# Gathers in runs of three, each run behind the landing of the run before it

**Profile.** How to read it: one execution, slowest core, us unless ns; L and a number is a source line. 1 busy time by engine, 2 the same in 40 slices (tenths; PEclk the granted TensorE clock), 3 DMA queues, 4 the chain that set the end, 5 groups by cost and what they waited for, 6 DMA issues and landing times.

```text
span 658.4 us, 11435 instructions
## 1 busy us (share of the span) xinstructions
PE 636.8 (97%) x4928; PEld 198.3 (30%) x4928; DVE 536.1 (81%) x513; ACT 241.5 (37%) x181; POOL 404.0 (61%) x423
## 2 busy tenths in 40 slices
PE   3889999999999999999999999999999999999998
PEld 1332322323323333233322323322222222222243
DVE  5998999999879796979679989877787888878800
ACT  3656878778335465555134346000000000000002
POOL 5777677776766676676667667666666666550000
PEclk9999999999999999999999999999999999999999
DMA  7933303022223112102220202002212202001000
GB/s 281 344 91 93 93 14 93 13 51 79 71 60 82 24 45 61 44 13 61 61 62 14 60 12 62 14 12 60 61 22 52 62 12 61 12 11 49 1 0 1
DMA packets 26963, 38.08 MB, mean 58 GB/s; under 512 B 9552, under 2 KB 16352, under 8 KB 26784
## 3 DMA queue, kind: packets, MB, share of 16 engines
q1 hardware_dynamic: 13568, 30.49, 14.1%
q0 software_dynamic: 13312, 6.84, 7.0%
q10 hardware_dynamic: 32, 0.01, 0.0%
HBM read 22.36 MB, written 0.01 MB: 34 GB/s over the span
## 4 chain that ended last, share of the span: by engine, by line
PE 92%; DVE 2%; DMA 2%; ACT 2%; issue 1%; SPq 1%; DVEq 0%
PE tps L729 33%; PE zps L751 29%; PE mlp_ps L802 16%; PE mlp_ps L782 10%; PE tps L802 4%; DVE prods L707 1%; DMA ids<-in_hot_ids 1%; DVE hot L650 1%; DMA eT<-eT 1%; SPq L463 0%; PE zps L738 0%; ACT parts L553 0%; ACT hot L564 0%; ACT hot L561 0%; ACT eT L572 0%
## 5 line engine op out<-in xcount | busy, mean ns | idle before, releaser
L707 DVE TENSOR_TENSOR prods<-tps,eT 128x1024 f32<-128x1024 f32 x400 | 468.4, 1217 | 83.5 <-PE tps L729 78.8
L514 POOL DMA_INDIRECT rows<-in_table,idx x416 | 403.3, 970 | 185.2 <-DVE prods L707 92.0
L729 PE MATMUL tps<-eT,weights 32*128 32x512 f32 x1600 | 239.2, 640 | 3.1 <-ACT eT L579 2.2
L751 PE MATMUL zps<-prods,select 128*32 128x512 f32 x1600 | 202.7, 601 | 1.4 <-DVE prods L707 0.5
L729 PEld LDWEIGHTS tps<-eT,weights 32*128 32x128 f32 x1600 | 70.1, 182 | 129.2 <-DVE prods L707 84.6
L782 PE MATMUL mlp_ps<-hot,parts 128*32 128x512 bf16 x1344 | 94.2, 390 | 14.2 <-ACT parts L553 10.4
L561 ACT ACTIVATE hot<-ids,minus_code 128x2048 bf16<-128x2048 int16 x47 | 93.8, 1995 | 27.1 <-PE mlp_ps L782 26.8
L564 ACT ACTIVATE hot<-hot,ones 128x2048 bf16<-128x2048 bf16 x47 | 94.1, 2002 | 1.5
L802 PE MATMUL mlp_ps<-zs,w1s 128*128 128x512 f32 x182 | 88.3, 613 | 0.0
L751 PEld LDWEIGHTS zps<-prods,select 128*32 128x32 f32 x1600 | 36.9, 108 | 147.9 <-DVE prods L707 82.1
L530 ACT ACTIVATE zs<-zps 128x512 f32<-128x512 f32 x28 | 16.7, 597 | 137.0 <-PE zps L751 137.0
(11 more groups left out here) (29 smaller groups left out, 49.2 us busy)
## 6 DMA issues: line engine op xcount, KB each, us to landing
eT<-eT SPq DMA_DIRECT2D x38, 192.0 KB
ids<-in_hot_ids SPq DMA_DIRECT2D x14, 512.0 KB, 4.1
rows<-in_table,idx POOLq DMA_INDIRECT x416
eT<-eT SPq DMA_DIRECT2D x38, 128.0 KB
eT<-eT SPq DMA_DIRECT2D x38, 64.0 KB
zs<-in_hot_table SPq DMA_DIRECT2D x4, 512.0 KB, 9.1
w1s<-in_w SPq DMA_DIRECT2D x1, 1792.0 KB
weights<-in_wt SPq DMA_DIRECT2D x1, 960.0 KB
```

The costliest lines, as they stand in the source:

```text
L514: pool.indirect_dma_start(rows[:, k % ROW_SLOTS, m * EMB:(m + 1) * EMB], None, table, bass.IndirectOffsetOnAxis(ap=idx[:, g, t, m:m + 1], ...
L707: dve.tensor_tensor(prods[:, at % PROD_SLOTS, 2 * half:2 * half + 2, :], tps[:, (2 * at + half) % PAIR_BANKS, :, :], tiles, ALU.mult).then ...
L729: last = pe.matmul(tps[:, (2 * at + half) % PAIR_BANKS, bank, :], weights[part, n, :], eT[part, slot_of(t, g), :], start=True, stop=True)
L751: last = pe.matmul(zps[EMB * r:EMB * (r + 1), :], select[:, off:off + EMB], prods[:, at % PROD_SLOTS, bank, :], start=kt < KT - 1 and slot ...
```

**Starting point.**

| what | value |
| --- | --- |
| time, median of three | 657.43 us |
| the profiled execution: time, span | 660.15 us, 658.4 us |
| TensorE busy | 636.8 us, 97% |
| VectorE busy | 536.1 us, 81% |
| GpSimd busy | 404.0 us, 61% |
| ScalarE busy | 241.5 us, 37% |
| DMA of GpSimd's queue (software_dynamic) | 13312 packets, 6.84 MB, 7.0% of 16 engines |
| chain that ended last, by engine | PE 92%, DVE 2%, DMA 2%, ACT 2% |
| granted TensorE clock | 1.00 |

**Reference program.**

```python
e = jnp.stack([tbl_0[ids[:, 0]], ..., tbl_39[ids[:, 39]]], axis=1)   # (2048, 40, 32), float32
I, J = np.triu_indices(40, k=1)                                      # 780 pairs of fields
z = jnp.einsum('bke,kef,bkf->bk', e[:, I, :], W, e[:, J, :])         # one bilinear form per pair
h = jnp.concatenate([z, dense_ctx], axis=1)                          # (2048, 796)
h = jnp.maximum(h @ W_top1 + b_top1, 0.0)                            # 512
h = jnp.maximum(h @ W_top2 + b_top2, 0.0)                            # 256
y = h @ W_top3                                                       # (2048, 1)
```

**Modification.** The marks of the plan are looked at only before the gathers 0, 3, 6, 9, 12 and 14 of a group. Before each of these, except the very first of the kernel, GpSimd also waits until the gather issued just before it has landed. `landed` gives the semaphore of that gather's slot and the count it has when all gathers up to it have landed.

```diff
-PARTS_AT = list(range(GATHERS))
+PARTS_AT = [0, 3, 6, 9, 12, 14]
...
+def landed(k, m):
+
+    i = k * GATHERS + m - 1
+    return i // GATHERS % ROW_SLOTS, 16 * (i // GATHERS // ROW_SLOTS * GATHERS + i % GATHERS + 1)
...
                 for m in range(GATHERS):
                     if m in PARTS_AT:
-
+                        if k + m > 0:
+                            slot, count = landed(k, m)
+                            pool.wait_ge(rows_gathered[slot], count)
                         if GATHERS_DUE[k * GATHERS + m] < 0:
                             wait(pool, hot_used, units_due(k, m))
                         else:
                             wait(pool, multiplied, halves_due(k, m))
```

**Outcome.**

| | before | after |
| --- | --- | --- |
| time, median (range), ten runs each | 657.47 us (656.74 to 657.77) | 866.34 us (856.91 to 871.57) |
| the profiled execution: time, span | 660.15 us, 658.4 us | 860.61 us, 858.8 us |
| TensorE busy | 636.8 us, 97% | 697.7 us, 81% |
| VectorE busy | 536.1 us, 81% | 536.9 us, 63% |
| GpSimd busy | 404.0 us, 61% | 399.2 us, 46% |

What follows compares the result with a forecast made beforehand. GpSimd's gathers were to bound the kernel: 16 x 0.97 + 10 x 0.30 + 6 x 1.55 = 27.8 us per group, 26 groups from about 5 us, then 62 us behind them: 790 us, range about 743 to about 860 us.

Steps and rivals of the forecast that it cites:

- The slack of about 2.7 us per group: In GpSimd's gathers before the change: a group takes about 22.6 us, 16 gathers in a row 19.9 us, the rest waits for marks.
- 1.55 us from the end of a gather to the start of the next run: On GpSimd at each landing wait: estimated gap with landing, completion signal and next start, in place of 0.30 us.
- 723 us for 26 groups: GpSimd's whole chain of gathers after the change, at 27.8 us per group.
- 62.0 us of work behind the last transpose: At the kernel's end: work that can't begin earlier, 658.4 - 596.4 us, added after the last group is there.
- TensorE and VectorE wait for each group: Across all groups: the 6 us lead is used up at once, gathers become the bound and both engines wait.
- The bounds, about 743 us for a gap of 1.25 us and about 860 us for one of 2.0 us: Whole kernel time if the landing wait between two runs of gathers is shorter or longer than estimated.
- 728: Time in us at which the last group was forecast to be there, from a start at about 5 us.

**Why the prediction had the right side and too small a size.**

The main cause is what was forecast: GpSimd has to wait for the landing of a gather six times per group, and its chain of gathers, which had been barely ahead of its use, becomes the bound. With those waits taken out and the marks left as the change has them the kernel took 657.96 us, like the kernel before (657.89 us beside it); with the marks taken out and the waits left, 860.38 us; with landing waits at the same places that each ask for a landing one run older, 657.91 us. So all of the 209 us hang on waiting for the newest landing. How long GpSimd stands there is the step that was mis-sized: 1.97 us on average and not 1.55 us.

- **The slack of about 2.7 us per group.** Right in kind, and 2.2 us in size: the 2.7 us took a gather at 0.94 us, its length near the end, where the mean is 0.97 us. The total of the sum doesn't use it. A group's six run starts cost 6 x (1.97 - 0.30) = 10.0 us more than bare gaps, and the group grew by 7.8 us, from 22.5 to 30.3 us: the other 2.2 us were taken from the waits for marks that stood there before. With three landing waits per group in place of six the kernel took 743.3 us in its one execution; a cost without slack, half of the loss, would have been 762 us.
- **1.55 us from the end of a gather to the start of the next run (a run is the two or three gathers between two landing waits).** This is the step that failed. It measured 1.97 us on average over 155 run starts. The sum had 723 us for 26 groups and they took 787.8 us; the run starts alone account for 64 of these 65 us (305.6 us in place of 241.8 us). GpSimd's busy time was some 5 us less than forecast and the gaps inside the runs 6 us more.
- **Why 1.97.** The estimate was near the smallest gap that occurs (1.52 us), since it was built from one gather at the quiet end of the trace, where no other transfer was running, and a completion time that was guessed. Three things lie on top of it. Outside the first group, the starts other than that of a group have a median of 1.69 and a mean of 1.83 us: 35 us in 125 gaps over 1.55 us. In 83 of these neither SyncE's queue nor the instruction queue (q8 of the page, 39 packets in all) moved a packet in the 3 us from the start of the gather waited for; they have a mean of 1.67 us and none is over 1.85 us, which makes 10 us. The other 42 have packets of one or both beside them and a mean of 2.13 us; they make the other 25 us, and all 14 gaps over 2.2 us are among them. In the first group, while the weights load, five gaps of 4.57, 2.71, 5.16, 5.65 and 1.60 us: 12 us over. And at gather 0 of the other 25 groups 2.30 us: 19 us over. There one or two further waits stand ahead of the landing's; moving them away brought that gap to 1.64 us, but the one that was put before gather 12 added 0.4 us there, so that some 6 us were left of it (the whole kernel took 847.6 us, on another chip with shorter landings). Taking the landing waits out of the first group alone let the second start 10.4 us earlier, and the kernel took 845.4 us.
- **62.0 us of work behind the last transpose.** It took 64.9 us, at a mean granted clock of 0.95 in place of 1.00, and the last transpose started 1.6 us after the last gather's end. With the 64 us of the last gather this gives the profiled span: 728 + 64.3 + 1.6 + 64.9 = 858.8 us.
- **TensorE and VectorE wait for each group.** Nearly: 19 of 26 transposes waited for a landing, for 168.5 us in all. The groups are needed at uneven distances, the gathers go at an even pace, and the end follows the gathers all the same.
- **The bounds, about 743 us for a gap of 1.25 us and about 860 us for one of 2.0 us.** The measured 866.3 us lie above the upper one although the gap of 1.97 us is below its 2.0 us. The sum gives a span, and a time is 1.8 us more; the end took 2.9 us more than 62.0 and began 1.6 us after the last gather; and the median lies 5.7 us above the profiled execution. None of these was priced, and the times of the changed kernel spread over 14.7 us, against 1.0 us for the kernel before. That the gap itself came so close to its bound was not foreseen either: a mean over 155 starts includes the loads at the beginning, the collisions and the further waits.

A collision in the changed kernel shows where a long gap comes from. Six copies of `eT` are issued at 617.13 us by SyncE; three gathers follow, and the run behind them starts after 3.10 us (timelines of SyncE's queue and of GpSimd, then stretches of 0.5 us: length, GpSimd busy, clock, DMA, GB/s):

```profile
617.13 3.73 SPq L469 DMA_DIRECT2D eT<-eT  x6
```

```profile
619.67 0.94 POOL L522 DMA_INDIRECT rows<-in_table,idx  x1 [0.30 <-issue]
623.71 0.94 POOL L522 DMA_INDIRECT rows<-in_table,idx  x1 [3.10 <-DMA rows<-in_table,idx]
```

```profile
620.90:621.40 0.50, 0.00 (x0) 0.50 0.79 240
621.40:621.90 0.50, 0.00 (x0) 0.50 0.89 246
621.90:622.40 0.50, 0.00 (x0) 0.50 0.43 103
622.40:622.90 0.50, 0.00 (x0) 0.50 0.06 18
```

The gather ends on GpSimd at 620.61 us; the DMA engines are 79% to 89% busy for the next microsecond and moving 240 GB/s, where the last, undisturbed gather of the kernel before had shown 62 GB/s for a quarter of a microsecond. In those 3 us one packet of the instruction queue moves as well. That the gather waits behind the other packets is read from the coincidence, here and in the 42 starts above; no run took the copies away, and six of the 14 gaps over 2.2 us have nothing but packets of the instruction queue beside them.

The Trainium skill ("DMA: Bandwidth & Descriptors", section "Anatomy of one DMA — SWDGE (gpsimd) path") gives a DMA issued from GpSimd a fixed cost of about 2.0 us and 436 GB/s on top. For the 16,384 bytes of a gather that is an estimate of 2.04 us. The trace has 2.2 us at the least and 2.4 us as the median, counted from the start of the instruction. Taken from the Trainium skill's figure, with the 0.94 us of the instruction off and the 0.26 us of the next start added, the gap would have been estimated at 1.36 us, further from the truth than 1.55 us.

**What to carry to other kernels.**

A wait on the DMA that was issued last costs what is left of its latency (here 1.4 us and the 0.26 us to the next start), and costs nothing if it asks for one issued a run earlier; when transfers need to be held back, ask for an older one, with a semaphore that the newer ones don't raise. An engine at 61% busy can have next to no slack: count its gaps, take off those that stand between any two gathers (0.30 us each here), and only what is left may be spent. When a latency is multiplied by 150 in a sum, a value from one quiet place is its lower bound; take the busiest stretch as well, look at what else stands at the place of the wait, and let the range span both.

**What the runs showed of the hardware that was not expected.**

- A wait that stands ahead of one for the newest landing costs GpSimd time of its own, though its count had long been reached. With nothing ahead of the landing's wait the gap is 1.69 us, whether a mark's wait stands behind it or not (medians); with one wait ahead it is 2.1 to 2.2 us, with two 2.20 to 2.28 us. Where the landing asked for is a run older, or none is asked for, the same waits cost nothing: gaps of 0.30 us occur at the start of groups there and in the kernel before. The reason is open.
- TensorE's clock fell to the lower of its two levels after it had idled. It was granted in full throughout the kernel before. In the changed kernel TensorE stood idle for 9.48 us, then ran at 0.50 (1.2 GHz) and took 3.19 us for eight transforms that took 1.14 us seven microseconds later, as the clock came back (timeline; then the stretch, with length, TensorE busy, clock, DMA, GB/s):

```profile
706.95 3.19 PE L737 MATMUL tps<-eT,weights 32*128 32x512 f32 x8 [9.48 <-DVE eT L665]
...
713.59 1.14 PE L737 MATMUL tps<-eT,weights 32*128 32x512 f32 x8
```

```profile
706.90:711.00 4.10, 4.05 (x16) 0.50 0.07 12
```

  Little came of it but the 2.9 us behind the last transpose, because the gathers set the pace everywhere else: with the marks taken out, so that late products could not hold a gather back, the time stayed at 860 us.
- The Trainium skill's advice to issue a DMA early and to "wait on its semaphore late" ("DMA: Bandwidth & Descriptors", section "Rules for kernel authors") holds here: 155 waits on the newest landing cost 209 us, and 154 on the one a run older cost nothing that can be measured (ratio 0.9997, 0.9987 to 1.0007).
